# Key products of two attention heads in one matmul: stacked keys against block-diagonal queries

**Profiler page.** One profiled execution on the slowest core, in us unless ns is written; L12 is line 12 of the kernel. 1 busy time (PEld: TensorE's weight loads), 2 busy tenths in 40 slices (PEclk: granted clock), 3 DMA queues, 4 the chain that ended last, 5 costly groups with the idle time before them and its releaser, 6 DMA issues.

```text
span 921.6 us, 29236 instructions
## 1 busy us (share of the span) xinstructions
PE 659.0 (72%) x12366; PEld 534.3 (58%) x12366; DVE 509.5 (55%) x1713; ACT 294.6 (32%) x473; POOL 221.4 (24%) x219
## 2 busy tenths in 40 slices
PE   3511999821767999997999799999962811699850
PEld 3500567510336888886888688988862800266640
DVE  7977322144724566765666475867657787613210
ACT  2290143350633223332232223232322264043410
POOL 2000648863532000000000000032100000348864
PEclk9999999975975599998999899999886555579985
DMA  5182123325496223331424142443360506013332
GB/s 127 33 250 91 43 27 42 42 25 148 156 253 168 47 60 72 71 65 41 82 48 86 21 92 42 92 84 65 78 145 17 183 2 186 22 31 45 42 31 20
DMA packets 99531, 73.27 MB, mean 80 GB/s; under 512 B 26937, under 2 KB 92626, under 8 KB 99282
## 3 DMA queue, kind: packets, MB, share of 16 engines
q1 hardware_dynamic: 86226, 57.01, 25.8%
q0 software_dynamic: 13184, 14.43, 10.1%
HBM read 44.34 MB, written 27.01 MB: 77 GB/s over the span
## 4 chain that ended last, share of the span: by engine, by line
PE 50%; DVE 16%; POOL 14%; issue 10%; DMA 6%; ACT 1%; SPq 1%; DVEq 0%; POOLq 0%; ACTq 0%
PE banks L1014 11%; PE banks L1017 10%; PE banks L1080 5%; PE banks L1039 5%; PE banks L1070 5%; POOL out_dram L566 5%; POOL x_mid L566 5%; DVE arena L1131 3%; POOL arena L555 3%; PE banks L1031 2%; PE banks L856 2%; DVE arena L1157 1%; DMA x_mid<-arena 1%; PE banks L943 1%; DVE arena L1378 1%
## 5 line engine op out<-in xcount | busy, mean ns | idle before, releaser
L787 ACT ACTIVATE arena<-banks 128x1024 f32<-128x1024 f32 x96 | 98.3, 1024 | 226.5 <-PE banks L1039 226.5
L1378 DVE TRANSPOSE_TENSOR_REDUCE arena<-banks 128x32 f32<-128x1024 f32 x96 | 120.0, 1250 | 58.2 <-PE banks L1017 57.4
L1014 PE MATMUL banks<-arena 128*128 128x32 bf16 x3072 | 127.2, 194 | 17.0 <-issue 11.6
L1014 PEld LDWEIGHTS banks<-arena 128*128 128x128 bf16 x3072 | 106.7, 101 | 37.5 <-issue 34.7
L1017 PE MATMUL banks<-arena 64*128 64x32 bf16 x3072 | 109.6, 175 | 1.5 <-issue 1.4
L1017 PEld LDWEIGHTS banks<-arena 64*128 64x128 bf16 x3072 | 90.1, 94 | 11.4 <-issue 1.8
L555 POOL DMA_INDIRECT arena<-table,arena x64 | 61.8, 965 | 126.2 <-DVE arena L1288 107.9
L613 POOL COPY arena<-arena 128x576 f32 (+1 forms) x8 | 5.3, 667 | 320.6 <-PE banks L1070 320.6
L718 ACT ACTIVATE arena<-banks,arena 128x512 f32<-128x512 f32 x64 | 44.0, 687 | 95.5 <-PE banks L943 95.5
L943 PE MATMUL banks<-arena 128*128 128x512 f32 x128 | 65.7, 651 | 1.8 <-DVE arena L1320 1.8
L1039 PE MATMUL banks<-arena 128*128 128x64 bf16 x1536 | 65.7, 199 | 1.4 <-issue 1.3
(11 more groups left out here) (181 smaller groups left out, 1012.5 us busy)
## 6 DMA issues: line engine op xcount, KB each, us to landing
query_parts<-arena SPq DMA_DIRECT2D x8, 768.0 KB, 4.8
arena<-query_parts SPq DMA_DIRECT2D x16, 384.0 KB
table<-arena SPq DMA_DIRECT2D x2, 2176.0 KB, 9.4
arena<-in_L_ffn_fc2s_dram SPq DMA_DIRECT2D x4, 1024.0 KB, 10.7
arena<-query_parts SPq DMA_DIRECT2D x16, 256.0 KB
key_parts<-arena SPq DMA_DIRECT2D x8, 384.0 KB, 5.8
arena<-key_parts SPq DMA_DIRECT2D x8, 384.0 KB
head_outputs<-arena SPq DMA_DIRECT2D x128, 18.0 KB
```

The costliest lines, as they stand in the source:

```text
L787: nc.scalar.activation(dst, psum[:, 2 * r:2 * r + 2, :].rearrange("p u (h n) -> p u h n", h=H), ACT.Exp, scale=HD ** -0.5).then_inc(s_prob, 1)
L1014: pe.matmul(sc[:, :, 2 * a:2 * a + 2], rel_k[:, y:y + P], q_st[:, r, :, q0 + 2 * a:q0 + 2 * a + 2], start=(a == 0), stop=False, skip_group ...
L1378: step(v.tensor_reduce(mp, psum[:, 2 * (s % 3):2 * (s % 3) + 2, :].rearrange("p u (h n) -> p (u h) n", n=32), AX.X, ALU.max, apply_transpo ...
```

**Starting point.**

- runs, us: 916.47, 922.71, 923.72 (median 922.71)
- profiled execution, us: 923.29
- span of its instructions, us: 921.6
- busy TensorE / VectorE / ScalarE / GpSimd, us: 659.0 / 509.5 / 294.6 / 221.4
- first L1014, last L1017, us from the span's start: 281.40, 666.7

**Computes.**

```python
x = x + 0.5 * ffn(layernorm(x), ...)            # 16 sequences of 256 tokens, width 128
x = x + attn(layernorm(x), Wq, Wk, Wv, Wo, pek, pev)
x = x + 0.5 * ffn(layernorm(x), ...)            # 8 experts, each takes its 512 best tokens

def attn(x, ...):                               # 16 heads of 8 channels
    scores = einsum('bhqd,bhkd->bhqk', Q, K) / SCALE
    scores = scores + einsum('bhqd,qkd->bhqk', Q, pek[idx]) / SCALE    # relative keys
    attn = softmax(where(causal, scores, -inf))
    out = einsum('bhqk,bhkd->bhqd', attn, V) + einsum('bhqk,qkd->bhqd', attn, pev[idx])
    return out @ Wo.T
```

**Patch.** One matmul makes the key products of two heads. `k_two` holds the 48 stacked key partitions of head 2g in the partitions 0 to 47 and those of head 2g + 1 in 48 to 95. `q_two` is block-diagonal: for each head its 48 query partitions stand in its own half of the partitions, and the other half is zero. A matmul over 96 partitions with 2 x 32 columns then gives both heads' scores, and 8 of them (L1022 of the kernel after) take the place of 16. `q_st` stays, for the relative keys alone.

For this a pair of sequences needs 18 loads, two at each place where one stood: six for `q_st` as before, six for `q_two` (8 heads each) and six for `k_two` (8 heads each). VectorE clears `q_two` once, in all 128 partitions, where it cleared 32 partitions of `k_st`. To make room, the buffers of query parts (`q_part`) are laid over `v_pair`, `o_sb`, `r_tmp` and `r_sb`; so GpSimd and VectorE wait, before the first pair, until all stores of query parts have landed (`s_pst` 0 and 2).

```diff
@@ -66,7 +66,7 @@
-        LOADS = 3 * len(RUNS)
+        LOADS = 6 * len(RUNS)
...
@@ -152,32 +152,34 @@
-        k_st, at_k = place(2 * H * PT // 2)
-        k_st = k_st.bitcast(BF16).rearrange("p (r h n) -> p r h n", r=2, h=H)
+        q_two, at_k = place(2 * H * PT // 2)
+        q_two = q_two.bitcast(BF16).rearrange("p (r g o n) -> p r g o n", r=2, g=H // 2, o=2)
+        k_two = place(H * PT // 2)[0].bitcast(BF16).rearrange("p (r g n) -> p r g n", r=2, g=H // 2)
         v_all = place(NT * H * 9)[0].rearrange("p (t h n) -> p t h n", t=NT, h=H)
-        v_pair = place(2 * 4 * H * 9)[0].rearrange("p (r t h n) -> p r t h n", r=2, t=4, h=H)
+        v_pair, at_pair = place(2 * 4 * H * 9)
+        v_pair = v_pair.rearrange("p (r t h n) -> p r t h n", r=2, t=4, h=H)
+        o_sb = place(2 * 512)[0].rearrange("p (r g n) -> p r g n", r=2, g=4)
+        r_tmp = place(512)[0]
+        r_sb = place(2 * H * 16)[0].rearrange("p (h b u) -> p h b u", h=H, b=2)
...
-        k_words = arena[:, at_k:at_k + H * PT].rearrange("p (h n) -> p h n", n=PT // 2)
+        q_two_words = arena[:, at_k:at_k + H * PT]
...
-        q_part = place(2 * QP)[0].bitcast(BF16).rearrange("p (r n) -> p r n", r=2)
+        q_part = place(2 * QP, at_pair)[0].bitcast(BF16).rearrange("p (r n) -> p r n", r=2)
...
@@ -326,18 +328,17 @@
-        def stacked(pr, r, spread):
+        def stacked(pr, r):
 
             for a, b in RUNS:
                 for c in range(2):
                     lanes = slice((TERMS * c + a) * HD, (TERMS * c + b) * HD)
-                    q = qs[c, 0:b - a, :, :, bass.ds(pr * PT, PT)]
-                    k = ks[3 - (b - a):3, :, :, bass.ds(pr * PT, PT)]
-                    if spread:
-                        q, k = (x.rearrange("w d h n -> (w d) h n") for x in (q, k))
+                    q = qs[c, 0:b - a, :, :, bass.ds(pr * PT, PT)].rearrange("w d h n -> (w d) h n")
+                    plain = qs[0, 0:b - a, :, c:H:2, bass.ds(pr * PT, PT)].rearrange("w d h n -> (w d) h n")
+                    k = ks[3 - (b - a):3, :, c:H:2, bass.ds(pr * PT, PT)].rearrange("w d h n -> (w d) h n")
                     yield q_st[lanes, r, :, :], q
-                    if c == 0:
-                        yield k_st[lanes, r, :, :], k
+                    yield q_two[lanes, r, :, c, :], plain
+                    yield k_two[lanes, r, :, :], k
...
@@ -447,8 +448,9 @@
-                    if i >= 4 and loads:
-                        sp.dma_start(*loads.pop(0)).then_inc(s_first, 16)
+                    for _ in range(2):
+                        if i >= 4 and loads:
+                            sp.dma_start(*loads.pop(0)).then_inc(s_first, 16)
...
@@ -466,13 +468,14 @@
                             if loads:
                                 sp.wait_ge(s_score, NS * pr + s + 1)
-                                sp.dma_start(*loads.pop(0)).then_inc(s_load[1 - r], 16)
+                                for _ in range(2):
+                                    sp.dma_start(*loads.pop(0)).then_inc(s_load[1 - r], 16)
...
@@ -607,6 +610,8 @@
                     if first:
                         pool.wait_ge(s_vr, NT // 4)
+                        for i in (0, 2):
+                            pool.wait_ge(s_pst[i], 16 * (NP // 2))
...
@@ -1013,9 +1018,10 @@
-                        for h in range(H):
-                            last = pe.matmul(sc[:, h], k_st[0:64, r, h, L * b + P * kb:L * b + P * kb + P],
-                                             q_st[0:64, r, h, q0:q0 + 32],
+                        for g in range(H // 2):
+                            last = pe.matmul(sc[:, 2 * g:2 * g + 2, :],
+                                             k_two[0:96, r, g, L * b + P * kb:L * b + P * kb + P],
+                                             q_two[0:96, r, g, :, q0:q0 + 32],
                                              start=False, stop=False, skip_group_check=True)
...
@@ -1328,7 +1334,7 @@
-                v.memset(k_words[32:64], 0.0).then_inc(s_zero, 1)
+                v.memset(q_two_words, 0.0).then_inc(s_zero, 1)
...
@@ -1427,6 +1433,8 @@
                 per = 2 * NS * 3
+                for i in (0, 2):
+                    dve.wait_ge(s_pst[i], 16 * (NP // 2))
                 pair(0, 0, 0)```

On TensorE, inside a slot of pair 0 with a chunk: from the transposed maxima (L1031, after it L1037) over the subtraction of maxima (L1039, L1045), relative keys (L1014, L1019) and key products (L1017, L1022) to a chunk of values (L1070, L1076). Before:

```order
L1031 MATMUL banks<-arena 32x128
L1039 MATMUL banks<-arena 128x64 x16
L1014 MATMUL banks<-arena 128x16x2 x16
L1017 MATMUL banks<-arena 128x32 x16
L1070 MATMUL banks<-arena 9x128 x16
L1014 MATMUL banks<-arena 128x16x2 x16
```

More of the change, by code:

```diff
@@ L164, in macaron_block @@
         eye2 = place(32)[0].bitcast(BF16)
-        o_sb = place(2 * 512)[0].rearrange("p (r g n) -> p r g n", r=2, g=4)
-        r_tmp = place(512)[0]
-        r_sb = place(2 * H * 16)[0].rearrange("p (h b u) -> p h b u", h=H, b=2)
         own_q = place(4)[0]
@@ L434, in attention @@
                 sp.dma_start(rel_v, bass.AP(pv_ext.tensor, 0, [[HD, P], [1, 2 * P * HD]])).then_inc(s_rv, 16)
-                loads = list(stacked(0, 0, True))
+                loads = list(stacked(0, 0))
                 for i in range(2 * NP):
@@ L468, in pair @@
                             sp.wait_ge(s_pst[i], 16 * (NP // 2))
-                    loads = [] if last else list(stacked(pr + 1, 1 - r, True))
+                    loads = [] if last else list(stacked(pr + 1, 1 - r))
                     def load_in(slots):
```

**Forecast.** TensorE alone was taken to bound the attention's second stage. A 49.2 us gain, less 11.7 for VectorE, 2.1 for head stores and 4.1 for the start, left 31.3 off 923.3: 892.0 us, range 879 to 907.

**Outcome.** The kernel now needs 2.7% less time.

The changed kernel takes 894.82 us, the median of 4 runs (892.06 to 896.36); the kernel before, with one more run beside it, 921.03. The ratio is 0.973, with a 95% interval of 0.970 to 0.976. The forecast was 892.0 us, with 879 to 907 for its range. The profiled execution took 896.36 us (before 923.29), so 27 us went where 31 had been forecast.

A forecast was written before the change was run, and what follows sets the result against it.

The forecast's parts named there:

- the forecast case: Whole kernel: 892.0 us, 31.3 us off the profiled 923.3; chance 0.57.
- The switch goes: TensorE, ahead of the key products: 96 partitions run like 128, so the 0.104 us remainder disappears.
- Rival 1: Ahead of the key products: 96 partitions still pay the 0.104 us; 903 us, chance 0.13.
- Pitch and slot: TensorE key products: 8 matmuls at 0.0288 us, 0.079 left behind them; a full-clock slot 3.17 us instead of 3.74.
- VectorE: Slots 1, 2, 4 and 6: TensorE waits for late partial maxima, 1.67 us a pair, 11.7 in seven pairs.
- The start: Start of the scores: added load bytes cost 3.1 us (0 to 6), VectorE's query-store wait 1.0; 4.1 together.
- VectorE's new wait: Before the first pair: VectorE waits for the query stores to land, 1.0 us taken, between 0 and 1.9.
- The head stores: Stores after slot 8 leave behind an added load, delaying ScalarE's copy and slot 11: 0.30 us a pair, 2.1 in all.
- The stops of "issue": TensorE stretches waiting for nothing the profile shows; the prediction had no term for their growth.
- rival 4: TensorE: new waits of 0.4 to 0.5 us bring back the half clock in many slots; 935 us, chance 0.05.
- rival 2: Waits of VectorE, head stores and start couple, giving back 17.6 us more; 910 us, chance 0.17.
- rival 3: Pair 0 goes to the full clock, and start and stores cost nothing; 880 us, chance 0.08.

The follow-up runs named there:

- the first experiment: Kernel before, with each of its 16 key products reading 96 partitions instead of 64, the added ones zero; 904.67 us, ratio 0.984.
- The sixth experiment: Changed kernel with the second half of `reduce_relative` moved behind the slot's partial maxima on VectorE; 894.05 us, ratio 0.971.
- the second experiment: Changed kernel without the six `q_two` loads for a pair, key products reading zeros instead; 870.22 us, ratio 0.946.
- the third experiment: Changed kernel with the 18 loads issued three at a place in slots 0 to 5; 945.24 us, ratio 1.028.
- the seventh experiment: Changed kernel with balanced loads, slot 8's head stores first, `reduce_relative` split over two buffers, VectorE's query-store wait behind pair 0; 875.36 us, ratio 0.954.

**Why the prediction was right, and where its terms were not.**

The time was forecast at 892.0 and is 894.8; the forecast case, not a rival, is what happened. That the sum came so close is in part luck, since misses of both signs cancel in it. By its steps:

- **The switch goes: shown.** The slot of the first experiment has it alone. The 0.104 us stands with 64 partitions and not with 96, all else equal. Here the trace agrees with the Trainium skill, "TensorEngine Tiling (Array Packing)", section Key Properties, where changing the tiling mode drains the engine. Which mode 96 rows take is not said there; the first experiment shows that they pay no switch beside groups of 128. Rival 1, whose sign was 0.59 between L1019 and L1022, is out: it is 0.49.
- **Pitch and slot: right.** 0.0288 was taken, 0.0287 is measured. The remainder of 0.079 behind the keys was taken to stay at both places; it went ahead of L1037 and stayed ahead of the chunk. So a slot is 3.13 and not 3.17, and the 79 slots gave 3 us more than forecast.
- **VectorE: right.** Without disturbance the four slots are 0.47, 0.51, 0.42 and 0.41 us longer than the others (forecast 0.39, 0.50, 0.39, 0.39). Two rows of TensorE from the kernel after, and the row of VectorE that begins the same slot, show the mechanism of the earlier trace rows:

```profile
380.71 0.40 PE L1022 MATMUL banks<-arena 96*128 96x64 bf16 x8
381.39 0.28 PE L1037 MATMUL banks<-arena 128*32 128x128 f32 x1 [0.28 <-DVE arena L1386]
```

```profile
379.83 1.25 DVE L1384 TRANSPOSE_TENSOR_REDUCE arena<-banks 128x32 f32<-128x1024 f32 x1
```

  381.39 is 1.56 after 379.83, as the 1.48 + 0.06 of the prediction had it. In the pairs 1 to 7 of this profile TensorE has such a wait 16 times where 28 were forecast; a stop ahead of the others can hide it. The sixth experiment adds that this term was not won back by itself.
- **The start: mis-sized.** 3.1 us for the loads was taken (0 to 6); it is 5.4 in this trace, and 7.2 by the second experiment. The rows of the start, from the timeline of all engines:

```profile
286.81 0.66 PE L1019 MATMUL banks<-arena 128*128 128x32 bf16 x16 [4.90 <-DMA arena<-key_parts]
...
289.88 1.25 DVE L1384 TRANSPOSE_TENSOR_REDUCE arena<-banks 128x32 f32<-128x1024 f32 x1 [6.23 <-DMA query_parts<-arena]
...
291.43 0.40 PE L1037 MATMUL banks<-arena 128*32 128x128 f32 x1 [1.71 <-DVE arena L1386]
```

  The step reckoned bytes alone. But the stage ahead of the scores waits for its own stores as well: between 255 and 290 us ScalarE's cast into the buffers of parts, L740, sits idle 17.4 us until query and key parts are stored (9.8 and 7.6), before the change 15.6, without the `q_two` loads 14.1. This fits loads that slow the stores, stores that hold back the last projections, and these the last loads; no run took that path apart. Executions differ in this by some microseconds: the profiles of the six kernels with these loads of pair 0 begin at 284.1 to 287.7. VectorE's new wait was taken at 1.0 us. Slot 1 of pair 0 grew from 3.00 to 3.93 by it: right.
- **The head stores: right in kind, twice as large, by another path.** 2.1 us were forecast, through the exponential to slot 11. The rows of ScalarE and TensorE show a nearer one:

```profile
410.62 0.59 ACT L799 COPY arena<-banks 128x512 f32<-128x512 f32 x1 [3.31 <-DMA head_outputs<-arena]
```

```profile
409.69 0.40 PE L1022 MATMUL banks<-arena 96*128 96x64 bf16 x8
411.26 1.06 PE L1076 MATMUL banks<-arena 128*9 128x128 f32 x32 [1.16 <-ACT arena L799]
```

  The copy waits for the stores, as forecast; the next chunk of values writes the bank that it reads, and waits for it, ahead of slot 11. The slots concerned are 3.87 to 4.36 us in four pairs, 3.9 us over their 3.12 together.
- **The stops of "issue": missed.** No step had them. In the kernel before they are 14.9 us, and 1.3% of the chain in the earlier trace rows; the prediction took them as given. They are 8 us more after the change, and away from the new turns of the loop 16.5 us where they were 4.0. The same sum is 3.1 without the `q_two` loads, 57.5 with the loads earlier and 5.7 with the loads balanced, all with one TensorE program: the loads set them. They are not the only thing: in the first experiment, with the loads of before, it is 11.3 us, in one profile. There TensorE runs the old number of instructions, and q8 brings as many packets, in less time.
- **The clock (rival 4): not so.** In the pairs 1 to 7 TensorE spent some 27 us at the half clock, where it was 24; both are a granted clock of 0.96 there. That 0.95 stands against 0.97 from 318 us on is about half due to the end of pair 0, at half clock to 321.7 us. Waits of some tenths of a us, as the one at 381.39, are followed by groups at the full clock (L1045 behind it takes 0.63 us). The seven stretches at half clock in these pairs each follow a stop of "issue", of 1.4 to 3.4 us; after the stops of 7 us in the third experiment it is the same. The Trainium skill, "TensorE: Matmul & The Clock Gate", section "HAM oscillation", has long idle gaps bring the lower clock back. The stops of 7 us agree with it; the seven stretches go beyond it, since those stops are much shorter.
- **Rivals 2 and 3.** Something of rival 2 came true, in the start and the head stores (4 us more than forecast). Of rival 3 a little did. The reason given against it was that nothing in pair 0 gains TensorE work, and yet pair 0 has the full clock from 301.3 to 308 us; a stop of 1.2 us falls into that stretch, and behind it the half clock is back to 321.7.

```profile
301.30:308.00 6.70, 4.60 (x130) 4.25 (x130) 4.27 (x12) 1.54 (x2) 0.00 (x0) 1.00 1.04 129
```

  Its slot 4 takes 3.07 us there, where it took 3.86. In the first and the seventh experiment pair 0 kept the full clock from 294.4 and 301.4 us on.

The terms add up only roughly. The pairs 1 to 7 won 29.2 us where 32.5 were forecast. Shorter slots stand for 3 us more; the head stores for 2 less; "issue" for 6.5 less in these pairs (21.4 against 14.9); the rest, 2 us the other way, is waits that cover one another, and the clock, which were not separated.

**What to carry to other kernels.**

In the key products 96 partitions cost no more than 64, and spared the switch from groups of 128 to 64: where groups of both kinds alternate, it is worth filling the smaller one up even with zeros, and better with a second head. But such operands are paid for in loads: here the six loads of `q_two` for a pair cost 24 us of the 51 that the profiled kernel without them wins (923.3 to 872.4). Price what the added transfers delay, the stores beside them and the instruction packets that share the DMA engines, and not their bytes alone.

**What was not expected of the hardware.**

- TensorE can run out of instructions when loads fill the DMA engines: its stops without a named releaser end 1.3 to 2.2 us after an instruction packet. The stops are 9.5, 12.3, 23.2 and 64.0 us in the kernels with the same TensorE program, by number and order of the loads; the longest is 8.5 us.
- At the full clock a 32-column bf16 matmul has the same pitch of 0.026 us with 64 and with 96 partitions, and a 64-column one 0.029 with 96 and with 128. Twice the columns cost 0.003 us. L1019, 32 columns with 128 partitions, has 0.030 to 0.031; its columns are two queries of each of 16 heads, and which of the two differences makes it was not tried.
- The remainder between the key products and the following float32 matmul is 0 ahead of the transpose L1037 and about 0.1 us ahead of the chunk, in the changed kernel and in the first experiment. Why they differ was not tried.
